# Field products of a recommendation tower: common's stores and turned's loads on ACT's queue, layer 1 later, a prologue with three PSUM slots

**Profile.** The page is one execution under the profiler, slowest core; times in us unless marked ns, Lnnn a source line. Parts: engine busy times, 40 slices in busy tenths (PEclk is TensorE's granted clock), DMA queues, the critical chain, the costliest instruction groups (busy, mean ns, idle before and its releaser), DMA issues. The chain is left out here.

```text
span 457.1 us, 6457 instructions
## 1 busy us (share of the span) xinstructions
PE 375.7 (82%) x2436; PEld 142.0 (31%) x2436; DVE 303.1 (66%) x305; ACT 127.7 (28%) x228; POOL 196.4 (43%) x196
## 2 busy tenths in 40 slices
PE   0005956995799899888997998899989998999997
PEld 0002211321244224312431243134323431444554
DVE  1003439787747994999489948995899599992000
ACT  1003000331222342233232422242422341127433
POOL 5777777787777877877606770000000000000000
PEclk9999986997899899999999999899989999999999
DMA  7000088266775787677757875776477658700000
GB/s 204 7 7 7 14 198 203 63 189 187 188 182 157 199 197 174 177 186 188 180 165 186 195 172 168 204 190 166 167 194 202 188 167 206 186 2 0 1 1 0
DMA packets 27204, 64.78 MB, mean 142 GB/s; under 512 B 7247, under 2 KB 10759, under 8 KB 27180
## 3 DMA queue, kind: packets, MB, share of 16 engines
q1 hardware_dynamic: 21036, 62.87, 51.2%
q0 software_dynamic: 6144, 1.59, 3.2%
HBM read 58.06 MB, written 6.38 MB: 141 GB/s over the span
## 5 line engine op out<-in xcount | busy, mean ns | idle before, releaser
L395 DVE TENSOR_TENSOR pairs<-spread,units 128x1024 f32<-128x1024 f32 x192 | 223.3, 1213 | 19.7 <-DMA units<-x_dram 13.5
L367 POOL DMA_INDIRECT emb<-in_tbl,ids_sb x192 | 196.2, 1022 | 76.8 <-issue 57.6
L593 PE MATMUL acc<-pairs,w_sb 128*64 128x512 f32 x768 | 199.8, 624 | 16.2 <-DVE pairs L395 15.5
L395 DVE TENSOR_TENSOR pairs<-turned,common 120x1024 f32<-120x1024 f32 x42 | 51.1, 1217 | 44.4 <-DMA turned<-x_dram 44.4
L593 PEld LDWEIGHTS acc<-pairs,w_sb 128*64 128x64 f32 x768 | 45.6, 139 | 107.1 <-DVE pairs L395 55.5
L593 PE MATMUL acc<-pairs,w 120*64 120x512 f32 x180 | 54.8, 694 | 10.0 <-DVE z L400 5.6
L567 PE MATMUL spread<-x0parts,sel 72*128 72x512 bf16 (+1 forms) x140 | 47.0, 425 | 10.7 <-DVE pairs L395 8.7
L455 ACT ACTIVATE x<-acc 128x512 f32<-128x512 f32 x31 | 18.6, 599 | 120.7 <-PE acc L593 120.7
L610 PE MATMUL misc<-ident_b,parts 128*72 128x128 bf16 x120 | 10.8, 241 | 41.0 <-DVE parts L297 37.1
L468 ACT ACTIVATE x0diag<-misc,mask 128x384 f32<-128x384 f32 x64 | 31.7, 614 | 15.6 <-PE misc L613 15.6
L628 PEld LDWEIGHTS misc<-x0diag,x2t 128*64 128x64 f32 x512 | 26.0, 137 | 18.8 <-issue 16.5
(11 more groups left out here) (38 smaller groups left out, 144.5 us busy)
## 6 DMA issues: line engine op xcount, KB each, us to landing
units<-x_dram SPq DMA_DIRECT2D x64, 512.0 KB, 6.5
turned<-x_dram SPq DMA_DIRECT2D x42, 480.0 KB
x_dram<-x SPq DMA_DIRECT2D x32, 128.0 KB
emb<-in_tbl,ids_sb POOLq DMA_INDIRECT x192
x_dram<-common SPq DMA_DIRECT2D x14, 96.0 KB
x_dram<-common SPq DMA_DIRECT2D x14, 56.0 KB
w_sb<-in_w SPq DMA_DIRECT2D x2, 384.0 KB
wt_sb<-in_wt SPq DMA_DIRECT2D x1, 512.0 KB, 5.8
```

Source lines behind the costliest of these rows:

```text
L367: pool.indirect_dma_start(out=e3[:, f, :], out_offset=None, in_=tables[f], in_offset=bass.IndirectOffsetOnAxis(ap=ids_sb[:, t, f:f + 1], a ...
L395: dve.tensor_tensor(pairs[buf][0:rows, :], source[0:rows, :], other[0:rows, h * HALF:(h + 1) * HALF], ALU.mult).then_inc(pairs_done, 1)
L593: last = pe.matmul(acc[half * H:(half + 1) * H, :], w, pairs[buf][0:rows, half * BLK:(half + 1) * BLK], start=first, stop=final)
```

**Old kernel.**

| what | before |
| --- | --- |
| median of 3 runs (lowest to highest) | 459.18 us (458.23 to 460.17) |
| the profiled execution: time, span | 458.9 us, 457.1 us |
| TensorE busy | 375.7 us (82%) |
| VectorE busy | 303.1 us (66%) |
| ACT busy | 127.7 us (28%) |
| GpSimd busy (gathers) | 196.4 us (43%) |
| DMA moved | 64.78 MB, mean 142 GB/s |
| mean granted TensorE clock | 0.963 of full speed |

**Computes.**

```python
e = jnp.stack([tbl_0[ids[:, 0]], ..., tbl_23[ids[:, 23]]], axis=1)      # 1024 x 24 x 16
Xk = X0 = e
for W in (W0, W1, W2):                                                  # 64 rows out of each
    Wr = W.reshape(24, Xk.shape[1], 64)
    Xk = jnp.einsum('bfd,bhd,fho->bod', X0, Xk, Wr)
    outs.append(Xk.sum(axis=2))
z = jnp.concatenate(outs, axis=1)
h = jnp.concatenate([z, dense_ctx], axis=1)
h = jnp.maximum(h @ W_top1 + b_top1, 0.0)
h = jnp.maximum(h @ W_top2 + b_top2, 0.0)
y = h @ W_top3
```

**Modification.** ACT takes over from SP the stores of common's rows (right after it has copied a half of common) and the loads of turned (the first half's at three and four items after common's place, the second half's two items after the chunk was used); SP keeps x1 and units. x0_stored becomes one semaphore per half. In the middle steps layer 1 stands at items 14, 16, 18, 22, 24, 26; in the first step common, layer 1, the side rounds and the split of tile 1 stand later. In the prologue the split of tile 0 is done in two parts, the first 18 fields as soon as they are gathered, and acc2 serves as a third PSUM slot, so that the items of the first half come ahead of the second half of common; the sum of x1's first half stands behind the products.

```diff
--- before.py
+++ after.py
@@ -106,16 +106,21 @@
 
 SIDE = {0: ("xt", 0), 2: ("xt", 1), 5: ("x2t", 0), 7: ("x2t", 1), 9: ("gram", 0), 11: ("gram", 1),
         13: ("gram", 2), 15: ("gram", 3), 17: ("z3", 0), 21: ("x0t", 0)}
-SIDE_FIRST = {6: ("xt", 0), 8: ("xt", 1), 22: ("x0t", 0)}
+SIDE_FIRST = {9: ("xt", 0), 11: ("xt", 1), 23: ("x0t", 0)}
 SIDE_LAST = {n: s for n, s in SIDE.items() if s[0] != "xt"}
-MIDDLE = Plan((12, 14, 16, 21, 23, 26), (4, 8), (0, 1), SIDE, {20: 2})
-FIRST = Plan((17, 19, 21, 24, 25, 26), (10, 13), (1, 0), SIDE_FIRST, {4: 1, 24: 2})
-BEFORE_LAST = Plan((12, 14, 16, 21, 23, 26), (4, 8), (0, 1), SIDE)
+L1_AT = (14, 16, 18, 22, 24, 26)
+MIDDLE = Plan(L1_AT, (4, 8), (0, 1), SIDE, {20: 2})
+FIRST = Plan((20, 21, 22, 24, 25, 26), (13, 16), (0, 1), SIDE_FIRST, {8: 1, 25: 2})
+BEFORE_LAST = Plan(L1_AT, (4, 8), (0, 1), SIDE)
 FINAL = Plan(side=SIDE_LAST)
 PER_STEP = len(MIDDLE.items)
 assert FIRST.items[-LAG:] == MIDDLE.items[-LAG:] and PER_STEP % PAIR_BUFS == 0 and PRO % PAIR_BUFS == 0
 
 SUM_AT = 4
+
+
+EARLY = 18
+PRO_USES = [("common", 0), 0, 1, 2, ("common", 1), 3, 4, 5]
 
 TAIL_ROUNDS = [("x2t", 0), ("x2t", 1)] + [("gram", r) for r in range(4)] + [("z3", 0)]
 MLP_COLS = [(0, BLK), (BLK, B - P - BLK), (B - P, P)]
@@ -204,12 +209,15 @@
         ids_in = sem("ids_in")
         const_done = sem("const_done")
         gathered = [sem(f"gathered{s}") for s in range(2)]
+        early_in = sem("early_in")
+        late_in = sem("late_in")
+        early_split = sem("early_split")
         split_step = sem("split_step")
         misc_ready = sem("misc_ready")
         misc_free = sem("misc_free")
         spread_ready = sem("spread_ready")
         common_done = sem("common_done")
-        x0_stored = sem("x0_stored")
+        x0_stored = [sem(f"x0_stored{h}") for h in range(2)]
         turned_in = [sem(f"turned_in{c}") for c in range(L1_CHUNKS)]
         x1_stored = sem("x1_stored")
         units_in = [[[sem(f"units_in{s}_{h}_{j}") for j in range(UNIT_GROUPS)] for h in range(2)] for s in range(2)]
@@ -280,22 +288,31 @@
             body(TILES - 2, 0)
             body(TILES - 1, 1)
 
+        def pro_source(n):
+
+            return (spread[1], acc2.rearrange("p a c -> p (a c)"), spread[0], acc2.rearrange("p a c -> p (a c)"),
+                    spread[0], spread[1])[n]
+
+        def split_fields(eng, par, lo, hi, done, base):
+
+            src = emb[par][:, :].rearrange("p (f d) -> p d f", f=F)[:, :, lo:hi]
+            r = rest[:, :].rearrange("p (d f) -> p d f", f=F)[:, :, lo:hi]
+            part = [parts[:, :, k * F + lo:k * F + hi] for k in range(PARTS)]
+
+            eng.tensor_copy(part[0], src).then_inc(done, 1)
+            eng.wait_ge(done, base + 1)
+            eng.tensor_tensor(r, src, part[0], ALU.subtract).then_inc(done, 1)
+            eng.wait_ge(done, base + 2)
+            eng.tensor_copy(part[1], r).then_inc(done, 1)
+            eng.wait_ge(done, base + 3)
+            eng.tensor_tensor(part[2], r, part[1], ALU.subtract).then_inc(done, 1)
+
         def split(eng, t, par):
 
-            src = emb[par][:, :].rearrange("p (f d) -> p d f", f=F)
-            r = rest[:, :].rearrange("p (d f) -> p d f", f=F)
-
-            eng.wait_ge(gathered[par], (t - par) * (8 * F) + 16 * F)
-
-            after(eng, common_done, 2 * t)
-            eng.tensor_copy(parts[:, :, 0:F], src).then_inc(split_step, 1)
-            eng.wait_ge(split_step, 4 * t + 1)
-            eng.tensor_tensor(r, src, parts[:, :, 0:F], ALU.subtract).then_inc(split_step, 1)
-            eng.wait_ge(split_step, 4 * t + 2)
-            eng.tensor_copy(parts[:, :, F:2 * F], r).then_inc(split_step, 1)
-            eng.wait_ge(split_step, 4 * t + 3)
-            eng.tensor_tensor(parts[:, :, 2 * F:3 * F], r, parts[:, :, F:2 * F], ALU.subtract)\
-                .then_inc(split_step, 1)
+            eng.wait_ge(gathered[par], (t - par) * (8 * F) + par * (16 * F))
+
+            eng.wait_ge(common_done, 2 * t)
+            split_fields(eng, par, 0, F, split_step, 4 * t)
 
         block = ctx.enter_context(nc.Block())
 
@@ -325,29 +342,9 @@
                     sp.dma_start(units[slot][:, j, h * HALF:(h + 1) * HALF], rows.to_broadcast([UNITS, FIELDS, HALF]))\
                         .then_inc(units_in[slot][h][j], 16)
 
-            def turn_fields(t, h):
-
-                sp.wait_ge(common_done, 2 * t + h + 1)
-                for first, rows in ((0, F), (F, X0_ROWS - F)):
-                    sp.dma_start(x0_dram[h][first:first + rows, :],
-                                 common[0:rows * J_CHUNK:J_CHUNK, h * HALF:(h + 1) * HALF]).then_inc(x0_stored, 16)
-                sp.wait_ge(x0_stored, 64 * (t - 1) + 32 * (h + 1))
-                for c in range(L1_CHUNKS):
-
-                    if h == 1:
-                        sp.wait_ge(pairs_done, item(t - 1, plan(t - 1).items.index(("L1", c, 0, 0))) + 1)
-                    elif t >= 2:
-                        sp.wait_ge(pairs_done, item(t - 2, plan(t - 2).items.index(("L1", c, 0, 1))) + 1)
-                    rows = x0_dram[h][c * J_CHUNK:c * J_CHUNK + F, :].rearrange("f (j x) -> f j x", j=1)
-                    steps = [list(d) for d in rows.ap]
-                    steps[1] = [HALF, J_CHUNK]
-                    sp.dma_start(turned[c][:, :], bass.AP(rows.tensor, rows.offset, steps)).then_inc(turned_in[c], 16)
-
             for h in range(2):
                 spread_units(0, 0, h)
             for t in range(1, TILES):
-                for h in range(2):
-                    turn_fields(t, h)
                 for h in range(2):
                     spread_units(t, t % 2, h)
 
@@ -367,7 +364,7 @@
                     pool.indirect_dma_start(
                         out=e3[:, f, :], out_offset=None, in_=tables[f],
                         in_offset=bass.IndirectOffsetOnAxis(ap=ids_sb[:, t, f:f + 1], axis=0),
-                    ).then_inc(gathered[t % 2], 16)
+                    ).then_inc(gathered[t % 2] if t else early_in if f < EARLY else late_in, 16)
 
 
             pool.wait_ge(ids_in, 16)
@@ -401,19 +398,20 @@
                                   x1_bank(tile, h)[:, :].rearrange("p (k d r) -> p k r d", d=D, r=8),
                                   AX_X, ALU.add).then_inc(z1_done, 1)
 
-            split(dve, 0, 0)
+            dve.wait_ge(early_in, EARLY * 16)
+            split_fields(dve, 0, 0, EARLY, early_split, 0)
+            dve.wait_ge(late_in, (F - EARLY) * 16)
+            split_fields(dve, 0, EARLY, F, split_step, 0)
 
             for n, what in enumerate(L1_ITEMS):
 
                 dve.wait_ge(common_done, what[3] + 1)
-                if n == 5:
-
-                    dve.wait_ge(x1_done, 1)
-
-                dve.wait_ge(spread_ready, 2 + n + 1)
-                product(n, what, spread[n % 2], 0, n % PAIR_BUFS)
-                if n == 5:
-                    sum_x1(0, 0)
+
+                dve.wait_ge(spread_ready, PRO_USES.index(n) + 1)
+                product(n, what, pro_source(n), 0, n % PAIR_BUFS)
+
+            dve.wait_ge(x1_done, 1)
+            sum_x1(0, 0)
 
             def body(i, slot):
                 z1_at = plan(i).l1_last[0] + LAG + 2 if has_next(i) else None
@@ -487,6 +485,27 @@
                 act.wait_ge(spread_ready, number + 1)
                 copy(common[:, h * HALF:(h + 1) * HALF], spread[buf][0:COMMON_ROWS, :]).then_inc(common_done, 1)
 
+            def store_fields(i, h):
+
+                act.wait_ge(common_done, 2 * (i + 1) + h + 1)
+                for first, rows in ((0, F), (F, X0_ROWS - F)):
+                    act.dma_start(x0_dram[h][first:first + rows, :],
+                                  common[0:rows * J_CHUNK:J_CHUNK, h * HALF:(h + 1) * HALF]).then_inc(x0_stored[h], 16)
+
+            def turn_fields(i, h, c):
+
+                if c == 0:
+                    act.wait_ge(x0_stored[h], 32 * (i + 1))
+
+                if h == 1:
+                    act.wait_ge(pairs_done, item(i, plan(i).items.index(("L1", c, 0, 0))) + 1)
+                elif has_last(i):
+                    act.wait_ge(pairs_done, item(i - 1, MIDDLE.items.index(("L1", c, 0, 1))) + 1)
+                rows = x0_dram[h][c * J_CHUNK:c * J_CHUNK + F, :].rearrange("f (j x) -> f j x", j=1)
+                strides = [list(d) for d in rows.ap]
+                strides[1] = [HALF, J_CHUNK]
+                act.dma_start(turned[c][:, :], bass.AP(rows.tensor, rows.offset, strides)).then_inc(turned_in[c], 16)
+
             def take_x1(last_item, tile, h, bank):
 
                 after(act, x1_stored, 64 * (tile - 1) + 32 * (h + 1))
@@ -507,7 +526,7 @@
             take(0, ("xt", 0), 1, -1)
             take(1, ("xt", 1), 1, -1)
             for h in range(2):
-                take_common(h, h, h)
+                take_common(PRO_USES.index(("common", h)), h, h)
             for h in range(2):
                 take_x1(3 * h + 2, 0, h, x1_bank(0, h))
 
@@ -526,6 +545,12 @@
                             if n == plan(i).common_at[h]:
```

(50 more changed lines are left out.)

**Predicted.** The prediction took the middle steps to be bound by the arrival of turned, with TensorE the next limit. From 459 us it took 18 for the middle steps and 6 for the prologue, added 2 for the first step: 437 us, 427 to 450.

**After the run.** New time over old: 1.120, so slower.

The changed kernel took 513.97 us (median of 10 runs, 508.51 to 515.62) beside 458.28 us of the kernel before. The ratio is 1.120, 95% interval 1.116 to 1.125: slower by 56 us, where 437 us was forecast. Runs of one kernel can stand some per cent apart, whatever the kernel, so ratios compare the faster runs of each; where only one of four is among these, all four times are given.

A forecast was written before the change was run, and what follows sets the result against it.

The forecast's parts named there:

- the price of the blocked ACT: Middle steps: ACT waiting 9.7 us for the store stalls its drains and TensorE; 1 us more a step, about 462 us; slower 0.06.
- The term for turned: Middle steps: most of VectorE's wait before the first layer 1 item goes; 3 us from each of six steps, 18 us.
- The prologue: Prologue: three slots and first-half items first save about 5 us, the shortened last split perhaps 1 more: 6 us.
- The 2 us that the first step was to lose: First step: layer 1 packed into its last ten items makes turned and units come late; 2 us lost.

**Why the prediction was wrong.**

**The main cause.** ACT runs its stream in order. The change put the wait for the landing of common's store and three issues of loads of turned (the shifted fields that layer 1 multiplies) in front of ACT's first drain of the gram (the side round in PSUM for layer 3), which TensorE waits for in every middle step. TensorE then stands still, so VectorE gets its next spread (rows of x0 that TensorE repeats in PSUM) late: VectorE's wait for spread rose from 14.1 to 81.1 us, and TensorE's wait for ACT's gram drain from no row to 28.5 us in six waits. Moving only these three loads, and with the first the wait, so that each stands behind a gram drain, took the kernel from 513.97 to 467.14 us (four runs, 458.24 to 473.21), with the same ten issues a step on ACT. Putting all transfers back on SP gave 467.99 us (465.26 to 470.46). So the place in ACT's order makes about 46 of the 56 us by the medians, and all of it by the fastest run with the loads moved.

**How the hold is made up.** With ACT issuing only the stores the kernel took 465.98 us (457.65 to 470.50); with ACT also waiting for their landing 492.08 us; with the loads of turned as well 513.97 us. The wait and the issues of the loads cost some 24 and 21 us, counted from the kernel with SP doing all (by the ratios 1.021, 1.074 and 1.120 to a kernel of 457 us); counted from the fastest run with the stores alone the wait would be some 34. TensorE's wait for the gram drain follows: none, 12.7 and 28.5 us. In one middle step the drain came 5.2 us after its matmuls had ended (240.5 to 245.67).

**The step that failed: the price of the blocked ACT.** The forecast of 437 us took 18 us off the middle steps for the wait for turned. The prediction had also named the way to the slower side, ACT waiting in order for the store so that its drains stand still, and priced it at 1 us a step more than before, 462 us, with a chance of 0.06. The mechanism was right and the size was not: the store did take 8.7 us to land, near the 9.7 us that it had named as the condition, and a middle step went from 45.4 us (213.33 to 258.73 on VectorE) to 54.7 us (229.42 to 284.12), 9.3 us more. It was priced as if the hold took the place of the wait for turned. The two are not exchanged one for one: the hold stops TensorE, and here a stopped TensorE mostly came back at the lower clock. In the changed kernel the granted clock was 0.50 behind each of the six stops for the gram (3.42 to 6.99 us); behind the one of 4.02 us eight matmuls took 3.68 us, and 1.89 at the full clock. With the wait for the store alone, 1.31 us of ACT's time made TensorE stand 1.49 us, and after 1.40 us at the full clock it ran at 0.55 for the next 3.8 us. The traces allow an estimate of the two parts. Beside the kernel with SP doing all, TensorE stood 28.5 us for the gram and was busy 400.4 instead of 380.7 us for the same 2436 matmuls, at a mean clock of 0.910 instead of 0.949: 28.5 and 19.7 us, where the spans differ by 41.9 (510.5 and 468.6), so a little of it took the place of other waits. With only the wait on ACT it is 12.7 and 12.9 us, where the spans differ by 22.9. No run held the clock by itself.

**The term for turned.** The forecast that the wait for turned would mostly go held: 44.4 to 6.7 us. That this would be worth 18 us did not, since other waits took its place. And it was not the queue that did it. With SP loading turned in the old order but layer 1 two items later the wait was 8.3 us; with ACT's queue but the old places it was 36.7 us, no less than the 36.6 us with SP's. The store's landing stayed as late on its own queue: it was issued at 228.73 and had landed at 237.39, 8.7 us, beside some 9.7 us from the store's issue to the first load on SP before. The issue time moved to ACT at 0.76 to 0.81 us an issue, where it was not free. The Trainium skill, "DMA: Bandwidth & Descriptors", section "Issuing engines are not separate DMA queues", says that transfers started by different engines run on the same 16 DMA engines and interleave, and that starting them on several engines saves only issue time. The landing, which gained about 1 us, agrees with that; that the transfers interleave no run here shows by itself.

**What the prediction left out: the later layer 1 delays the next tile.** Layer 1 makes x1, and x1 must go to DRAM and come back as units before the next step starts. For the middle steps the prediction gave this no price. With SP doing all, the new plans cost 13 us (467.99 against 454.50 us with only the new prologue). Waits for units rose from 11.2 to 23.3 us and waits for spread from 6.0 to 33.4, more than the 28.3 us that turned gave back. The traces show the way from the one to the other: with the later plans TensorE stood 3.64 us at the start of one step, and the granted clock in the 7 us behind was 0.62; with the old places it was busy for 6.87 of 7 us there, at 1.00. That this makes all of the 13 us is not shown, since the plans changed together; one run each of the two kernels with late layer 1 and less in front of the gram drain (457.65 and 458.24 us) shows hardly any of it.

**The prologue.** Forecast 6 us; the first layer 2 product came 2.86 us sooner (60.29 instead of 63.15), and alone the prologue gave a ratio of 0.996 (0.992 to 1.001), so no gain that is beyond doubt. The second half's products still wait 1.95, 1.72 and 1.72 us for TensorE's spreads, since TensorE does its contractions between them. The 2 us that the first step was to lose were about 3: by the second step's first product the two kernels are level (114.08 before, 114.29 after).

**Open.** The move to ACT costs about 26 us with the old places of layer 1 (480.84 against 454.50) and 46 with the later ones. With the old places TensorE even stood longer for the gram (35.2 us), but its busy time grew by less (372.2 to 381.6 us). That the old places hide part of the hold behind the wait for turned is likely, since VectorE waits for both in that kernel, but no run tells it apart. The later loads with the old places were not tried.

**What to carry to other kernels.**

Before giving transfers to a compute engine's queue, list what stands behind them in that engine's stream and who waits for it: here a wait or an issue in front of a drain that TensorE needs cost TensorE's time and then its clock. Put such issues behind the drain, and waits where the landing is long past; the number of issues mattered little here, their place nearly all. And when the consumer of a late transfer is moved back, follow what it produces: here the later layer 1 delayed the next step's units, and by the medians cost more than it gained.

**What the runs showed of the hardware.**

A stop of TensorE often cost more than its length. In the changed kernel the granted clock was 0.50 in the first 1.4 us behind each of the six stops for the gram (3.42 to 6.99 us) and in the 5 us behind the stop of 2.48 us shown above; behind one of 1.49 us, with only the stores and the waits on ACT, it was 1.00 for 1.40 us and then 0.55 for 3.80. The length of the stop does not tell it alone: in the 5 us behind stops of 1.50 us (at 291.60 in that same kernel), 1.93 us (at 335.91 in the changed kernel) and 2.73 us (at 167.68 with SP doing all) the clock stayed at 1.00. The kernel before has such falls too: 0.65 in the 4.9 us behind a stop of 2.69 us at 121.62.

An issue took the same on both engines: a load of turned 0.76 to 0.81 us on ACT in the steps shown and 0.80 on SP in the kernel before (2.40 for three), a store mostly 0.76 on ACT (1.52 for two). A load of units took about 0.62 on SP (2.47 for four). A store of 152 KB begun on ACT's queue while 2 MB of units were in flight on SP's landed 8.7 us later.
